# Layer-norm rows in a seven-stage eight-core kernel: the mean's broadcast matmul is issued ahead of the reciprocal square root

**Profile.** The page is one execution under the profiler, slowest core; times in us unless marked ns, Lnnn a source line. Parts: engine busy times, 40 slices in busy tenths (PEclk is TensorE's granted clock), DMA queues, the critical chain, the costliest instruction groups (busy, mean ns, idle before and its releaser), DMA issues. The chain is left out here.

```text
span 5865.0 us, 47731 instructions; the slowest of 8 cores (5826.4 to 5865.0 us)
## 1 busy us (share of the span) xinstructions
PE 3840.5 (65%) x16326; PEld 1768.9 (30%) x16586; DVE 2105.5 (36%) x3626; ACT 1333.5 (23%) x2162; POOL 190.6 (3%) x331
## 2 busy tenths in 40 slices
PE   1211211586859965776768677676859399996798
PEld 0100100232324431423324242332424144442344
DVE  5666667506101112425253342534322022221233
ACT  3332330232310003232333323233300011111000
POOL 0000001102010000000000000000000000001000
PEclk6555555798979986575757667575769699998899
DMA  2212216627266542010010101000056612213643
GB/s 68 72 50 79 72 50 212 197 72 218 90 201 204 174 128 55 1 43 22 22 43 1 43 1 43 15 29 29 1 130 228 143 36 72 72 36 90 221 178 113
DMA packets 295815, 521.96 MB, mean 89 GB/s; under 512 B 12928, under 2 KB 176800, under 8 KB 294560
## 3 DMA queue, kind: packets, MB, share of 16 engines
q1 hardware_dynamic: 243328, 335.57, 17.8%
q0 software_dynamic: 52256, 183.33, 11.0%
HBM read 358.18 MB, written 192.94 MB: 94 GB/s over the span
## 5 line engine op out<-in xcount | busy, mean ns | idle before, releaser
L676 PE MATMUL s_ps_r<-s_xnb,s_wT 128*128 128x512 bf16 x2007 | 466.3, 394 | 192.4 <-ACT s_h1s L690 147.9
L805 PE MATMUL s_ps_r<-s_h1b,s_wT 128*128 128x512 bf16 x2007 | 441.6, 380 | 71.1 <-DMA s_h1b<-h 69.0
L279 PE MATMUL s_ps_tr<-s_idf,s_xtok 128*128 128x128 f32 x256 | 58.5, 402 | 597.4 <-DMA s_xtok<-x 502.3
L1728 PE MATMUL s_ps_g<-s_xb,s_wg 128*128 128x512 bf16 x1506 | 365.6, 383 | 125.2 <-DMA s_wu<-wuT 99.1
L1853 PE MATMUL s_ps_r<-s_hgb,s_wT 128*128 128x512 bf16 x1504 | 332.7, 381 | 75.2 <-DMA s_wT<-wdT 73.3
L1734 PE MATMUL s_ps_u<-s_xb,s_wu 128*128 128x512 bf16 x1505 | 364.1, 382 | 1.8 <-issue 0.2
L1710 DVE TENSOR_TENSOR s_hg<-s_sg,s_ps_u 128x512 bf16<-128x512 bf16 x192 | 132.0, 688 | 611.8 <-PE s_ps_u L1734 489.1
L676 PEld LDWEIGHTS s_ps_r<-s_xnb,s_wT 128*128 128x128 bf16 x2048 | 205.5, 101 | 451.8 <-issue 227.6
L805 PEld LDWEIGHTS s_ps_r<-s_h1b,s_wT 128*128 128x128 bf16 x2048 | 200.7, 98 | 312.0 <-issue 71.6
L690 ACT ACTIVATE s_h1s<-s_ps_r,s_b1s 128x512 bf16<-128x512 f32 x256 | 175.9, 687 | 455.8 <-PE s_ps_r L676 282.5
L1608 PE MATMUL s_ps_r<-s_yb,s_wT 128*128 128x512 bf16 x1003 | 221.9, 381 | 58.3 <-DMA s_bos<-bo_c 57.3
(11 more groups left out here) (275 smaller groups left out, 5440.2 us busy)
## 6 DMA issues: line engine op xcount, KB each, us to landing
s_wf<-W1T POOLq DMA_DIRECT2D x64, 512.0 KB, 5.2
s_wf<-W2T POOLq DMA_DIRECT2D x64, 512.0 KB, 6.1
h<-s_h1s SPq DMA_DIRECT2D x8, 4096.0 KB, 15.1
s_h1b<-h SPq DMA_DIRECT2D x8, 4096.0 KB, 35.5
hgT<-s_hg SPq DMA_DIRECT2D x8, 3072.0 KB, 11.4
s_hgb<-hgT SPq DMA_DIRECT2D x8, 3072.0 KB, 19.4
s_xtok<-x SPq DMA_DIRECT2D x32, 512.0 KB, 8.8
xT<-s_dX SPq DMA_DIRECT2D x64, 256.0 KB, 3.4
```

What stands on the lines that cost most here:

```text
L279: ti = t.transpose(ps_tr[half][:, j * 128:(j + 1) * 128], xtok[b % 2][:, tt * 1024 + jj * 128: tt * 1024 + (jj + 1) * 128], idf[:])
L676: S.inc(t.matmul(ps[:], wT[dc][:, ft * 128:(ft + 1) * 128], xnb[b % 2][:, dc * 512:(dc + 1) * 512], start=(dc == 0), stop=(dc == 7)), "t", ...
L805: S.inc(t.matmul(ps[:], wT[fc][:, do * 128:(do + 1) * 128], h1b[b % 2][:, fc * 512:(fc + 1) * 512], start=(fc == 0), stop=(fc == 31)), "t" ...
L1728: S.inc(t.matmul(ps_g[ft % 3][:], wg[dc][:, ft * 128:(ft + 1) * 128], xb[:, dc * 512:(dc + 1) * 512], start=(dc == 0), stop=(dc == 7)), "t ...
```

**Timings so far.**

| what | value |
|---|---|
| time, median of 3 runs | 6103.4 us (5875.63 to 6290.27) |
| time of the profiled execution | 5866.55 us |
| its span, slowest core (0) | 5865.0 us |
| spans of the eight cores | 5826.4 to 5865.0 us |
| TensorE (PE) busy | 3840.5 us, 65% of the span |
| VectorE (DVE) busy | 2105.5 us, 36% |
| ScalarE (ACT) busy | 1333.5 us, 23% |
| mean granted TensorE clock, core 0 | 0.744 of full speed |
| stage 4 norms run from, to | about 2240 us to 4110 us of the span |

**Task.**

```python
def _layernorm(x, axis=-1, eps=1e-5):
    m = jnp.mean(x, axis=axis, keepdims=True)
    v = jnp.var(x, axis=axis, keepdims=True)
    return (x - m) / jnp.sqrt(v + eps)
...
    x = x + s * g
    # --- layer 1 (recurrent) ---
    xn = _layernorm(x, axis=-1)                 # first norm of stage 4
    s = _L1_attn_ref(xn, ...)
...
    normed = _layer_norm(input_tensor, ln_gamma, ln_beta)   # second norm of stage 4
    out = _mamba2(normed, W_in, b_in, A_log, D_skip, dt_bias, W_out, b_out)
    return input_tensor + out
```

**Change tried.** In both norms TensorE no longer waits for ScalarE before the matmul that spreads the mean; that matmul now waits for VectorE's copies out of `ps_stat` alone, and only the second matmul waits for ScalarE. So that the label `s4_rows1v` can stand on the second copy, the variance goes on in `mrow2` instead of `vrow`, and ScalarE works in `mrow2`. The number of instructions, their shapes and their values stay the same. The edit for the second norm is the same with `rows2`.

```diff
@@ tensor
                 S.wait(t, f"s4_rows1v_{b}")
-                S.wait(t, f"s4_rows1a_{b}")
                 S.inc(t.matmul(ps_stat[:, :], onerow[:], murow[:],
                                start=True, stop=True), "t", label=f"s4_mub_{b}")
-                S.inc(t.matmul(ps_bc2[:, :], onerow[:], vrow[:],
+                S.wait(t, f"s4_rows1a_{b}")
+                S.inc(t.matmul(ps_bc2[:, :], onerow[:], mrow2[:],
                                start=True, stop=True), "t", label=f"s4_rb_{b}")
@@ scalar
-                S.wait(s, f"s4_rows1v_{b}")
-                S.chain(s.activation(vrow[:], vrow[:], AF.Ln), "a")
-                S.chain(s.activation(vrow[:], vrow[:], AF.Exp, scale=-0.5), "a",
+                S.wait(s, f"s4_rows1q_{b}")
+                S.chain(s.activation(mrow2[:], mrow2[:], AF.Ln), "a")
+                S.chain(s.activation(mrow2[:], mrow2[:], AF.Exp, scale=-0.5), "a",
                         label=f"s4_rows1a_{b}")
@@ vector
                 S.chain(v.tensor_scalar_mul(murow[:], ps_stat[0:1, :], 1.0 / D), "v")
-                S.chain(v.tensor_scalar_mul(vrow[:], ps_stat[32:33, :], 1.0 / D), "v")
+                S.chain(v.tensor_scalar_mul(vrow[:], ps_stat[32:33, :], 1.0 / D), "v",
+                        label=f"s4_rows1v_{b}")
                 S.chain(v.tensor_mul(mrow2[:], murow[:], murow[:]), "v")
-                S.chain(v.tensor_sub(vrow[:], vrow[:], mrow2[:]), "v")
-                S.chain(v.tensor_scalar_add(vrow[:], vrow[:], 1e-5), "v",
-                        label=f"s4_rows1v_{b}")
+                S.chain(v.tensor_sub(mrow2[:], vrow[:], mrow2[:]), "v")
+                S.chain(v.tensor_scalar_add(mrow2[:], mrow2[:], 1e-5), "v",
+                        label=f"s4_rows1q_{b}")
```

More of the change, by code:

```diff
@@ L1041, in _ @@
                 S.wait(t, f"s4_rows2v_{b}")
-                S.wait(t, f"s4_rows2a_{b}")
                 S.inc(t.matmul(ps_stat[:, :], onerow[:], murow[:],
                                start=True, stop=True), "t", label=f"s4_mub2_{b}")
-                S.inc(t.matmul(ps_bc2[:, :], onerow[:], vrow[:],
+                S.wait(t, f"s4_rows2a_{b}")
+                S.inc(t.matmul(ps_bc2[:, :], onerow[:], mrow2[:],
                                start=True, stop=True), "t", label=f"s4_rb2_{b}")
@@ L1302, in _ @@
                                          AF.Square), "a", label=f"s4_sq2_{b}_{dc}")
-                S.wait(s, f"s4_rows2v_{b}")
-                S.chain(s.activation(vrow[:], vrow[:], AF.Ln), "a")
-                S.chain(s.activation(vrow[:], vrow[:], AF.Exp, scale=-0.5), "a",
+                S.wait(s, f"s4_rows2q_{b}")
+                S.chain(s.activation(mrow2[:], mrow2[:], AF.Ln), "a")
+                S.chain(s.activation(mrow2[:], mrow2[:], AF.Exp, scale=-0.5), "a",
                         label=f"s4_rows2a_{b}")
@@ L1409, in _ @@
                 S.chain(v.tensor_scalar_mul(murow[:], ps_stat[0:1, :], 1.0 / D), "v")
-                S.chain(v.tensor_scalar_mul(vrow[:], ps_stat[32:33, :], 1.0 / D), "v")
+                S.chain(v.tensor_scalar_mul(vrow[:], ps_stat[32:33, :], 1.0 / D), "v",
+                        label=f"s4_rows2v_{b}")
                 S.chain(v.tensor_mul(mrow2[:], murow[:], murow[:]), "v")
-                S.chain(v.tensor_sub(vrow[:], vrow[:], mrow2[:]), "v")
-                S.chain(v.tensor_scalar_add(vrow[:], vrow[:], 1e-5), "v",
-                        label=f"s4_rows2v_{b}")
+                S.chain(v.tensor_sub(mrow2[:], vrow[:], mrow2[:]), "v")
+                S.chain(v.tensor_scalar_add(mrow2[:], mrow2[:], 1e-5), "v",
+                        label=f"s4_rows2q_{b}")
                 S.wait(v, f"s4_mub2_{b}")
```

**Forecast.** No engine is full; a serial chain through VectorE, ScalarE and two broadcast matmuls sets the pace in the norms. 16 times 1.84 us, 29.4 us, off the median of 6103.4 us gives 6074 us, range 5835 to 6180 us.

**Effect.** The edit saved 0.53% of the run time.

| | before | after |
|---|---|---|
| executions | 26 | 24 |
| lowest, highest time | 5863.67, 6290.27 us | 5825.77, 6276.96 us |
| median of all of them | 5885.85 us | 6019.94 us |
| ratio of the times, after to before | 1 | 0.9947 (95% interval 0.9922 to 0.9972) |
| time of the profiled execution | 5866.55 us | 5861.88 us |

The account below looks back on a forecast made before the run.

Parts of the forecast that it names:

- That TensorE stands free while VectorE and ScalarE work on the variance: In the norms: TensorE, idle 4.91 us, can start the mean's matmul some 0.14 us after the second row copy.
- The saving of 1.84 us per norm, 29.4 us in all: In both norms of 8 blocks: the second matmul and everything behind it come 1.84 us earlier, 16 times, about 0.5%.
- That the whole of it reaches the end: Behind each norm: tiles, sums and projection wait for it, so all 29.4 us should reach the end.
- The clock as the strongest way to the slower side: Projection kept at low clock: 61 us more per block, time near 6565 us; slower by over 2% given 0.04.
- The time of 6074 us: Whole kernel: the median of 6103.4 us less the gain of 29.4 us; within 2% given 0.91.
- the range of 5835 to 6180 us: Whole kernel: earlier executions' spread, 5866.55 to 6290.27 us, moved by the gain and cut at its upper end.

**Why the gain was forecast rightly and the time was not.**

**The cause.** The change makes the kernel faster by 0.53% (ratio 0.9947, 0.9922 to 0.9972), and the cause is that the matmul that spreads the mean no longer stands in the serial chain of each norm. With the wait for ScalarE put back alone, and the new buffers and labels kept, VectorE's wait before the first tile, summed over the eight first norms of a core, went from 30.2 back to the 43.9 us of the kernel before, the distance from the first to the last block's row computation from 1779 back to 1803.6 us, and the ratio to 1.0006 (0.9982 to 1.003), an interval that doesn't touch that of the change.

**That TensorE stands free while VectorE and ScalarE work on the variance: right.** The mean's matmul starts 0.14 us after the second row copy, as forecast, and ends 1.22 us before the second matmul starts. A second copy of it, added there, cost 0.16 us per norm; added behind the exponential, each of four copies cost 1.70 us.

**The saving of 1.84 us per norm, 29.4 us in all: the term that was mis-sized.** It measured 1.71 us per norm (idle time 5.45 to 3.74 us), 27.4 us over sixteen norms. The 1.84 us were the time from the start of the mean's matmul to the start of the next in the trace before. But 0.13 us of it belong to whichever matmul comes first after TensorE stood idle: the first of its two entries in the trace lasts 1188 ns and the other 1056. Before, the mean's matmul paid that; after, the variance's matmul starts after an idle time too and pays it as well. Source line 1025, the variance's matmul (minimum, median and maximum in ns; two entries for each matmul), before:

```profile
L1025 PE MATMUL s_ps_bc<-s_vrow,s_onerow x16: 1056/1056/1056, 2254.0 to 4058.2; 1*128 1x512 f32 x16
```

and after:

```profile
L1025 PE MATMUL s_ps_bc<-s_mrow,s_onerow x16: 1052/1120/1188, 2267.9 to 4047.9; 1*128 1x512 f32 x16
```

With five mean matmuls in a row the starts are 1.71 us apart, which is the price of one in a stream. "FP8 and Floating Point Precision" of the Trainium skill (Matmul Precision, TensorE Precision Notes) says that true FP32 takes four passes through the array, and "TensorE: Matmul & The Clock Gate" (Back-to-back issue gap) puts a pass of N columns at N/1.2 ns at the lower clock, 427 ns for 512. By these two the estimate is 4 x 427 = 1.71 us, and the trace agrees with the product, though it shows two entries that start 0.85 us apart and not four passes. The second of these pages of the Trainium skill also says (Step-by-step: what each phase is for) that a lone matmul can't hide its drain behind the next; the traces here show the 0.13 us and not what it consists of.

**That the whole of it reaches the end: right within stage 4, and as far as the time can tell.** From the first to the last block's row computation, that is over fourteen norms, the distance fell by 24.0 us (medians of eight cores, 1803.05 to 1779.05 us), 1.71 us each, so no later wait took it back. The ratio stands for 31 us (16 to 46), which holds the 27.4 us.

**The clock as the strongest way to the slower side: it didn't happen.** The fear was that the projection behind a norm would stay at the low clock. In block 1 TensorE's granted clock stayed at 0.50 in the norm and 0.93 in the projection, where it was busy for 71.18 us against 71.17, and a loss in any of the first seven blocks would show in the distance from the first to the last. With five mean matmuls in a row the granted clock over the 10.6 us of the group was still 0.50.

**The time of 6074 us: wrong, and the step that failed is the base.** The forecast took the gain from 6103.4 us, the median of three executions that lay at 5875.63, 6103.4 and 6290.27 us. Of 26 executions of the same kernel the median is 5885.85 us, and 5877 us for the sixteen on which the ratio rests; by either the base stood more than 215 us too high, seven times the gain. So the forecast time, read against what the kernel before really takes, says slower by some 3%, which the sum never said, while the measured change is 0.53% faster. The profiled execution of 5866.55 us, whose rows gave every term of the sum, was the better base: 5866.55 - 27.4 = 5839 us, and the ten executions of the changed kernel on which the ratio rests have a median of 5839.6 us. That the two agree to a microsecond is luck, since those ten lie between 5825.77 and 5882.68 us. The measured median of all executions, 6019.94 us, lies in the range of 5835 to 6180 us, but only since the range had been made about as wide as the scatter; that is no sign that the sum was right.

**What to carry to other kernels.**

When two results go to the same consumer and one of them is ready earlier, let the engine in between start on the early one, and wait for the late one only in front of the instruction that needs it; in both cases measured here the worth was the shorter of the moved work and the time that the late one still took (1.71 us, all of the moved matmul, and 3.26 us, all of the time to the exponential's end, once the moved work had been made five matmuls long). Price the moved instruction by the spacing inside a stream of them, not by its distance to the next one after an idle time. And take the base of a forecast from the execution whose rows carry the sum: where three executions differ by 7% and the change is worth 0.5%, their median says nothing about the change, while the distance between two rows inside the stage differed by 2 us at most between the cores of one execution, and showed a gain of 23 to 25 us on every core.

**What the runs showed that I had not expected.**

- Of the f32 matmul entries of 512 columns that spread a row in these norms, the first after TensorE stood idle lasts 1185 to 1189 ns and the others 1052 to 1056; entries in a row start 0.85 us apart, though each is shown as 1.06 us long.
- If a matmul runs right before the one that is waited for, the latter starts 0.29 us later and its 2.04 us shrink to 1.91, so a useless second copy of the mean's matmul cost only 0.16 us per norm.
- The stages ahead of stage 4 scatter by more than the change is worth: the cores reach stage 4 between 2196 and 2263 us in one execution of the changed kernel, and one core that came late made up part of the 29 us by which the time with five matmuls behind the exponential exceeded what its norms account for.
